# Patch filter: statistics behind the second masks, one convolution tap between the mixing products

**Profiler page.** One profiled execution on the slowest core, in us unless ns is written; L12 is line 12 of the kernel. 1 busy time (PEld: TensorE's weight loads), 2 busy tenths in 40 slices (PEclk: granted clock), 3 DMA queues, 4 the chain that ended last, 5 costly groups with the idle time before them and its releaser, 6 DMA issues. The chain is left out here.

```text
span 7401.7 us, 169466 instructions
## 1 busy us (share of the span) xinstructions
PE 6057.4 (82%) x68871; PEld 2676.8 (36%) x69380; DVE 6755.7 (91%) x6072; ACT 5239.9 (71%) x5319; POOL 3431.1 (46%) x1801
## 2 busy tenths in 40 slices
PE   6899999999999999899767777777777777756331
PEld 3433333333333333466323333333333333333220
DVE  7799999999999999799689999999999999976776
ACT  3388888888888888533568888888888888842000
POOL 2000000000000000000279999999999999964777
PEclk9999999999999999999889999999999999987665
DMA  2200000000000000000110000000000000022333
GB/s 42 62 9 9 11 11 9 10 9 9 12 9 10 9 9 9 6 7 7 49 33 6 6 6 6 6 6 6 6 6 6 6 6 6 6 57 77 83 83 82
DMA packets 146371, 150.02 MB, mean 20 GB/s; under 512 B 66412, under 2 KB 125580, under 8 KB 144732
## 3 DMA queue, kind: packets, MB, share of 16 engines
q1 hardware_dynamic: 119648, 85.76, 4.4%
q0 software_dynamic: 24576, 50.36, 2.6%
q10 hardware_dynamic: 1440, 3.75, 0.3%
HBM read 101.83 MB, written 37.95 MB: 19 GB/s over the span
## 5 line engine op out<-in xcount | busy, mean ns | idle before, releaser
L1842 POOL TENSOR_TENSOR k_image<-k_image,s_b 128x1024 f32<-128x1024 f32 x1152 | 2700.8, 2355 | 117.9 <-ACT k_image L1755 83.1
L748 ACT ACTIVATE att_prob<-att_scores,a_bound,a_temp 128x1024 f32<-128x1024 f32 x2048 | 2355.0, 1200 | 363.9 <-PE att_scores L698 363.9
L759 DVE TENSOR_TENSOR att_prob_lo<-att_prob 128x1024 f16<-128x1024 f32 x2048 | 2440.5, 1238 | 169.1 <-ACT att_prob L748 158.8
L683 POOL TENSOR_TENSOR k_image<-k_image,att_rden 48x512 f32 x32 | 68.6, 2144 | 2930.6 <-DVE att_rden L780 2930.6
L1755 ACT COPY k_image<-h_du 128x1024 f32<-128x1024 f32 x1152 | 1166.3, 1012 | 322.6 <-PE h_du L1689 322.2
L1805 DVE TENSOR_TENSOR_SCAN h_state_odd<-h_keep,k_image 128x1024 f32<-128x1024 f32 x576 | 1363.3, 2461 | 0.1
L1761 ACT ACTIVATE h_keep<-h_keep,h_decay 128x1024 f32<-128x1024 f32 x1152 | 1256.7, 1091 | 74.9 <-PE h_keep L1678 51.2
L698 PE MATMUL att_scores<-att_queries,att_keys 32*128 32x512 f16 (+1 forms) x20480 | 1293.2, 377 | 19.8 <-DMA att_queries<-qk_halves 17.1
L715 PE MATMUL att_sums<-att_prob,a_values 128*64 128x512 bf16 x8192 | 1129.6, 396 | 0.0
L1678 PE MATMUL h_keep<-h_rows,h_spread 128*128 128x512 bf16 x2303 | 698.1, 385 | 512.4 <-DVE h_state_odd L1805 263.5
L698 PEld LDWEIGHTS att_scores<-att_queries,att_keys 32*128 32x128 f16 (+1 forms) x20480 | 436.5, 93 | 793.0 <-ACT att_prob L748 409.4
(11 more groups left out here) (303 smaller groups left out, 6808.1 us busy)
## 6 DMA issues: line engine op xcount, KB each, us to landing
y_rows<-h_y_sb SPq DMA_DIRECT2D x1024, 3.0 KB
att_queries<-qk_halves SPq DMA_DIRECT2D x124, 128.0 KB, 2.2
parts<-t_part SPq DMA_DIRECT2D x48, 192.0 KB, 2.5
h_rows<-parts SPq DMA_DIRECT2D x128, 72.0 KB
b_shared<-cells,b_index POOLq DMA_INDIRECT x512, 2.6
qk_halves<-qkv_hi SPq DMA_DIRECT2D x128, 48.0 KB, 1.6
cells<-b_shared SPq DMA_DIRECT2D x4, 1536.0 KB, 5.1
att_keys<-qk_halves SPq DMA_DIRECT2D x32, 128.0 KB, 2.5
```

The source lines that it names most:

```text
L748: nc.scalar.activation(prob[:, u % RING, :], scores[:, u % SLOTS_S, :], ACT.Exp, bias=bound[:, 0:1], scale=temp[:, 0:1]).then_inc(prob_rea ...
L759: nc.vector.tensor_tensor(prob_lo[:, u % RING, :], prob[:, u % RING, :], prob_hi[:, u % RING, :], ALU.subtract).then_inc(low_ready, 1)
L1842: nc.gpsimd.tensor_tensor(drive[k % 3], du_sb[k % 3], b[:, c * CH:(c + 1) * CH], ALU.mult).then_inc(drive_ready, 1)
```

**Starting point.**

- median of 3 runs: 7412.86 us (7411.3 to 7414.11)
- the profiled execution's own time: 7403.98 us
- its span: 7401.7 us
- PE busy: 6057.4 us (82%)
- DVE busy: 6755.7 us (91%)
- ACT busy: 5239.9 us (71%)
- POOL busy: 3431.1 us (46%)
- masks (L1203), all 128 x 304: mean 473 ns
- mixing matmuls (L975), two for one product: mean 432 ns

**Task.**

```python
def _gn(v, G=16, eps=1e-5): ...          # mean and variance over 3 channels x H x W
def _L1_conv_ref(x, w_in, w_dw, fft_mask, w_out):
    y = einsum('oc,bchw->bohw', w_in, x)                 # 48 -> 288 channels
    yp = y in patches of 8 x 8
    yp = irfft2(rfft2(yp) * fft_mask)
    y = 3x3 depthwise convolution of the patches put together   # 9 taps
    x1, x2 = split(y, 2, axis=1)
    return einsum('oc,bchw->bohw', w_out, gelu(x1) * x2)  # 144 -> 48 channels
x = x + _L1_conv_ref(_gn(x), ...)
x = x + _L2_conv_ref(_gn(x), ...)        # its norm needs statistics of the sum above
```

**Patch.** The two statistics of a round stand behind the four masks of its second half on VectorE, instead of in front of them. On TensorE tap 8 of the depthwise convolution stands between the second and the third mixing product of the second half, instead of in front of the first one. In the first half nothing is moved.

```diff
-TAPS_BESIDE = ((range(0, 2), range(2, 4)), (range(0), range(4, TAPS)))
+TAPS_BESIDE = ((range(0, 2), range(2, 4), range(0)), (range(0), range(4, TAPS - 1), range(TAPS - 1, TAPS)))
@@ transform, TensorE
                     wait_past(pe, masked, q * 4 + max(0, t - 1))
                     nc.tensor.matmul(ps_y[:, t % 2, 0:MIX], spec[:, t, :], w_in[:, :], start=True,
                                      stop=True).then_inc(mixed, 1)
+                    if conv and t == 1:
+                        depthwise(r - 1, 1 - ph, TAPS_BESIDE[hf][2])
@@ iteration, VectorE
                 for t in range(5, 7):
                     taps(k, kph, t)
+                mix(r, 1)
                 if out:
                     if not isinstance(r, int) or r > 2:
                         count((r - 2) * 2 - 1)
                     count((r - 2) * 2)
-                mix(r, 1)
                 for t in range(7, TAPS):
                     taps(k, kph, t)
```

**Forecast.** The prediction took VectorE to bound the patch filter, busy 27.37 us of a 28.58 us round. Rounds growing by 0.7 to 0.9 us, 14 times, add about 11 us to 7412.9: 7424 us, between 7415 and 7430.

**After the run.** About level: a run takes 0.34% more time than it did.

The changed kernel takes 7437.52 us (median of 10 runs, 7430.41 to 7440.95), the kernel before 7412.25 us (10 runs, 7408.57 to 7414.36). The ratio is 1.0034, with a 95% interval from 1.0024 to 1.0043: slower by 25 us, where 11 us had been forecast.

What follows compares the result with a forecast made beforehand.

Steps and rivals of the forecast that it cites:

- Third mask behind the tap: Second half: third product follows tap 8, so VectorE waits 1.3 to 1.4 us there in place of 0.49 us.
- Nothing else changes on VectorE: VectorE's other half already finds its products ready, first half's masks restart TensorE's cycle; nothing there gives the added wait back.
- The sum: Whole kernel: each round grows by 0.7 to 0.9 us, over 14 rounds about 11 us, making 7424 us.
- The way to a time that isn't slower: Second half's masks end about 0.5 us sooner; if TensorE closes the round, 14 rounds gain 7 us: 7406 us.

**Why the prediction was wrong, and what the time went into.**

**The main cause.** Each round grew by 2.24 us (28.58 to 30.82), and 1.47 us of that is TensorE's clock, which fell to 0.50 for part of the first half, a place that the diff doesn't touch: 19.1 of the 29.6 us by which the whole filter grew. The statistics (1.3 us of VectorE) had stood between the first half's masks and the second half's, where TensorE has five taps to do. Behind the masks they stand on the way to the next first half's masks, where TensorE was already 1.08 us early. It now waited 2.52 us there in each round, and the matmuls behind the wait took 4.66 us where they had taken 3.17. With five matmuls of no use (1.29 us) put into that wait, the clock stayed at 1.00 and the round was 29.35 us; the whole kernel took 7419.77 us, 10 us more than the kernel before in place of 25: faster with more work.

**Third mask behind the tap.** The prediction said that tap 8, the convolution tap now standing between the second half's mixing products, would hold up the third product, a wait of 1.3 to 1.4 us in place of 0.49, and 0.7 to 0.9 us more for each round. With the clock kept up, the wait was 1.13 us and the round 0.77 us longer: right in place, and the wait was 0.2 us shorter than said. (The prediction added 1.19 us for two products and 0.81 from the third product to its mask; with the clock kept up, the tap followed the start of the first product by 1.02 us and the mask that of the third by 0.71.) The 1.33 us of the changed kernel match the forecast by luck: they include that its first product came late, which was not foreseen. The wait needs both parts of the change: with the tap moved alone the kernel took 7406.99 us against 7409.48 us (ratio 0.9996, interval 0.9986 to 1.0005), because the masks started late enough for the tap to be done.

**Nothing else changes on VectorE.** This is the step that failed. The prediction said that VectorE's other half "already finds its products ready" and that the masks of the first half start TensorE's cycle anew, and so put the first half at nothing; it cost 1.47 us a round. The first two products were ready, and the first mask did not wait. But TensorE's spare time of 1.08 us there was to grow by the very 1.3 us that the statistics took (2.52 us measured), and the prediction never wrote that sum down nor asked what a longer pause does to TensorE's clock. The third and fourth masks of the first half then waited 0.61 + 0.54 us instead of 0.49, and TensorE came to the second half so late that even its first product was waited for, 0.65 us. The prediction had that product in time.

**The sum.** 14 rounds at 0.8 us gave 11 us; with the clock kept up the kernel was indeed 10.3 us slower than before (7419.77 against 7409.48), and its filter 10.5 us longer from the first gate to the last (448.7 against 438.2). The clock adds 467.8 - 448.7 = 19.1 us by the traces, 13 rounds at 1.47. Together that is the 29.6 us by which the filter grew; the medians show 25 us, with an interval of 18 to 32 us. The forecast of 7424 us, 7415 to 7430, was too low by that one term. The prediction did give a chance of 0.26 to more than 0.2% slower, without naming anything that would bring it.

**The way to a time that isn't slower** was that TensorE closes the round and gains from the earlier masks. It does not: with the clock kept up by the five matmuls, TensorE still waited 1.30 us in each round, and the round grew by 0.77 us with VectorE's wait behind the tap. Earlier masks with the tap left in place, the statistics moved alone, took 7447.75 us, with the clock fallen as well.

**What supports the cause from another side.** In the kernel before with one tap left out, TensorE waits 2.37 us; there the clock fell in 8 of 13 rounds, and one of those took 29.80 us beside 28.58 us for rounds with the same instructions at full clock. The whole kernel took 7414.10 us against 7409.48 us (ratio 1.0005, interval 0.9995 to 1.0015): a fall in every round had been expected, and did not come. Why the same wait brought it in one round and not in the next stays open.

**What to carry to other kernels.**

Moving work on the engine that bounds the time, from behind one hand-over to another engine to in front of the next, moves the other engine's idle time as well: add the moved time to the wait that stands there now. Here that other engine was TensorE, and a wait of 1.1 us grown to 2.5 us turned a harmless pause into a lower clock, and the products behind it into the critical path. Matmuls that do nothing useful can pay where they fill such a pause; that the same spare time split into several short pauses would do as well is likely, but no run here tries it.

**What the runs showed of the hardware.**

- In the changed kernel, on a TensorE that is otherwise busy without a long gap, the lower clock followed the pause in every round from the second one on: after 1.93 us in the second round, after 2.52 us in each later one. During the pause itself the clock was still 1.00. With pauses of 1.08 us (before) and 1.30 us (filled) the clock was 1.00 in all these rounds. A pause of 2.37 us (one tap left out) was followed by it in 8 of 13 rounds.
- The fall isn't tied to the instruction: in the changed kernel the last two mixing products of the first half took 1.37 us in an early round (at 3222 us) and 2.36 us in the last one (at 3530 us), growing by about 0.1 us from round to round, as the lower clock set in a little earlier each time. By the Trainium skill, page "TensorE: Matmul & The Clock Gate", section "What's actually happening", the monitor behind the clock runs freely and is not started by the kernel; these drifting onsets agree with that.
- The Trainium skill, page "TensorE: Matmul & The Clock Gate", section "HAM oscillation — how this bites in real kernels", tells of a clock that falls in each turn of a loop because TensorE waits for DMA; here the same came from a wait for VectorE, at 1.47 us for each round.
